# A second product with 512 moving columns and blockwise turned output, a mix moved forward, and a last step by halves

## What was changed

The second product of all experts but the last has the weights stationary and 512 slots moving: 24 matmuls instead of 48, with output features on the partitions. VectorE turns each bank in blocks of 32 x 32 into `yo` while the next expert runs, two squares of four move from VectorE to ScalarE, ScalarE's copy to `yo` goes, and the store is four transfers, each of 32 partitions, with pieces of 32 elements. The last expert keeps the old form. After the experts, the difference and mix for pair RA + 1 stand ahead of the first use of the experts' output. In the last step both halves have a bank each and go through tanh, sum and store one by one.

```diff
             def store(e, u):
                 sp.wait_ge(o_ready, (e + 1) * 2)
-                sp.dma_start(yrows[bass.ds(e * C, C), :].rearrange("(s p) d -> p s d", p=P),
-                             yo[:, u, :, :]).then_inc(y_out[u], 16)
+                for i in range(4):
+                    sp.dma_start(yrows[bass.ds(e * C, C), :].rearrange("(j a) (o i c) -> i a o j c", a=Q, i=4, c=Q)[i],
+                                 yo[i * Q:(i + 1) * Q, u, :, :].rearrange("a s d -> a (s d)")
+                                 .rearrange("a (o j c) -> a o j c", o=K, c=Q)).then_inc(y_out[u], 16)
...
                 for f in range(FT):
                     pe.wait_ge(hid_lo, e * FT + f + 1)
-                    for s in range(ST):
+                    for o in range(0 if last else K):
+                        for a, b in ((HI, HI), (HI, LO), (LO, HI)):
+                            mm = pe.matmul(OB[2 * u + o][:, :], wvr[:, u, b, f, o * P:(o + 1) * P], hidr[:, a, f, :],
+                                           start=f == 0 and (a, b) == (HI, HI), stop=f == FT - 1 and a == LO)
+                    for s in range(ST if last else 0):
...
-                single3(t + 1, q, 1, REC)
-                step3(t + 1, q, 1, REC)
+                last3(t + 1)
...
             def expert(e, u, sent, ahead, last=False):
...
+                relu(e, 0)
...
+                wait_past(act, o_mm, e)
+                relu(e, 1)
+                high_sq(e, 0)
+                square(e, 1)
+                relu(e, 2)
+                high_sq(e, 1)
+                relu(e, 3)
+                high_sq(e, 2)
+                square(e, 3)
+                high_sq(e, 3)
...
-                if last:
-                    act.wait_ge(o_half, 1)
-                else:
-                    act.wait_ge(o_mm, e + 1)
-                wait_past(act, y_out[u], sent * 16)
+                if not last:
+                    return
+                act.wait_ge(o_half, 1)
+                act.wait_ge(y_out[u], sent * 64)
...
+            def turn_out(e, u, o, sent):
+
+                dve.wait_ge(o_mm, e + 1)
+                wait_past(dve, y_out[u], sent * 64)
+                dve.transpose(yo[:, u, 2 * o:2 * o + 2, :].rearrange("p s d -> p (s d)"), OB[2 * u + o][:, :])\
+                   .then_inc(o_ready, 1)
+
             def expert(e, u, n, key=True, last=False):
...
+                square(e, 0)
+                if last:
+                    early_low(EARLY + 1)
+                if e > 0:
+                    turn_out(e - 1, 1 - u, 0, n - 1 + u)
+                low_sq(e, 0)
+                if e > 0:
+                    turn_out(e - 1, 1 - u, 1, n - 1 + u)
+                square(e, 2)
+                low_sq(e, 1)
+                low_sq(e, 2)
                 if not last:
                     turn_in(e + 1, 1 - u, n + u)
...
             low_xr(BRIDGE, 0, 1)
+            ahead_xr(RA)
             first_y(0)
...
             low_x2(2)
-            ahead_xr(RA)
```

More of the change, by code:

```diff
@@ L220, in build @@
         einT_mm, ein_hi, ein_lo = sem("einT_mm"), sem("ein_hi"), sem("ein_lo")
-        h_mm, rel_ready, sq_ready = sem("h_mm"), sem("rel_ready"), sem("sq_ready")
+        h_mm, rel_ready = sem("h_mm"), sem("rel_ready")
+        sq_even, sq_odd = sem("sq_even"), sem("sq_odd")
         hid_hi, hid_lo = sem("hid_hi"), sem("hid_lo")
@@ L236, in build @@
         g_mm, g_sig, gz_ready, pre_ready = sem("g_mm"), sem("g_sig"), sem("gz_ready"), sem("pre_ready")
-        wx_in = sem("wx_in")
+        wx_in, h3_last = sem("wx_in"), sem("h3_last")
         p3_mm, out_ready, last_stored = sem("p3_mm"), sem("out_ready"), sem("last_stored")
@@ L277, in split_of, with last_half @@
             return lambda c, k: tile[:, c, :, k, :]
+        def last_half(o):
+            return (bank[5], bank[7])[o][:, 0:B]
         wz = wm[:, U_Z, :, :]
@@ L469, in _ @@
                 store_x3(n, n % 2, n // 2)
-            for t in range(T - 2, T):
-                sp.wait_ge(out_ready, t - (T - 2) + 1)
-                sp.dma_start(out[:, t * W:(t + 1) * W], xs[:, at(t)]).then_inc(last_stored, 16)
+            sp.wait_ge(out_ready, 1)
+            sp.dma_start(out[:, (T - 2) * W:(T - 1) * W], xs[:, at(T - 2)]).then_inc(last_stored, 16)
+            for k in range(K):
+                sp.wait_ge(out_ready, 2 + k)
+                sp.dma_start(out[:, (T - 1) * W + k * B:(T - 1) * W + (k + 1) * B],
+                             xs[:, T * W + k * B:T * W + (k + 1) * B]).then_inc(last_stored, 16)
             sp.wait_ge(summed[0], 16 * (NP // 2))
@@ L476, in _ @@
             sp.wait_ge(stored[1], 16 * (NP // 2 - 1))
-            sp.wait_ge(last_stored, 32)
+            sp.wait_ge(last_stored, 48)
         @block.tensor
@@ L733, in single3, with last3 @@
                 prod32(step_of(banks[q], s), wx, lambda k: xs[:, t * W + W + k * B:t * W + W + (k + 1) * B], start=True)
+            def last3(t):
+                pe.wait_ge(x3_ready, t + 1)
+                for k in range(K):
+                    for o in range(K):
+                        pe.matmul(last_half(o), wx[:, k, o * P:(o + 1) * P], xs[:, t * W + W + k * B:t * W + W + (k + 1) * B],
+                                  start=k == 0, stop=False, skip_group_check=True)
+                pe.wait_ge(h3_ready, t + 1)
+                for o in range(K):
+                    for k in range(K):
+                        mm = pe.matmul(last_half(o), wm[:, L3_H, k, o * P:(o + 1) * P], h3[:, 2, half(k)],
+                                       start=False, stop=k == K - 1, skip_group_check=True)
+                    mm.then_inc(p3_mm, 1)
             def last_pair(t, q):
@@ L984, in high_sq @@
             def high_sq(e, f):
-                act.wait_ge(sq_ready, e * FT + f + 1)
+                act.wait_ge(sq_odd if f % 2 else sq_even, e * 2 + f // 2 + 1)
                 act.activation(hidr[:, HI, f, :], hsq[:, f % 2, :], ACT.Copy).then_inc(hid_hi, 1)
@@ L994, in high_on, with relu, square @@
                    .then_inc(xr_hi, 1)
-            def expert(e, u, sent, ahead, last=False):
[L997 to L1008, removed]
+            def relu(e, f):
+                act.wait_ge(h_mm, e * FT + f + 1)
+                wait_past(act, sq_odd if f % 2 else sq_even, e * 2 + f // 2)
+                act.activation(hrel[:, f % 2, :], HB[f % 2][:, :], ACT.Relu).then_inc(rel_ready, 1)
+            def square(e, f):
+                act.wait_ge(rel_ready, e * FT + f + 1)
+                wait_past(act, hid_lo, e * FT + f - 1)
+                act.activation(hsq[:, 1, :], hrel[:, 1, :], ACT.Square).then_inc(sq_odd, 1)
+            def expert(e, u, sent, ahead, last=False):
+                relu(e, 0)
+                if isinstance(e, int) and e == 7:
+                    high_on(EARLY, EARLY)
+                if last:
+                    act.wait_ge(value_lo, E)
+                    high_on(EARLY + 1, 0)
+                wait_past(act, o_mm, e)
[8 more added lines that the diff above has]
+                high_sq(e, 3)
                 if last:
@@ L1108, in last_pair @@
                 state3(t, q, 0, i)
-                state3(t + 1, q, 1, i, REC)
+                for k in range(K):
+                    act.wait_ge(p3_mm, T + k)
+                    act.activation(h3[:, 3, half(k)], last_half(k), ACT.Tanh, bias=vec[:, V_B3, k:k + 1])\
+                       .then_inc(h3_last, 1)
             def pair_c(n, q, i, ahead):
@@ L1430, in _ @@
             dve.wait_ge(x1_ready, T)
-            TT = bank[0:2]
+            TT, OB = bank[0:2], bank[4:8]
             def low_in(e):
@@ L1451, in turn_in, with square @@
                        .then_inc(einT_mm, 1)
-            def expert(e, u, n, key=True, last=False):
[L1455 to L1465, removed]
+            def square(e, f):
+                dve.wait_ge(rel_ready, e * FT + f + 1)
+                wait_past(dve, hid_lo, e * FT + f - 1)
+                dve.tensor_tensor(hsq[:, 0, :], hrel[:, 0, :], hrel[:, 0, :], ALU.mult).then_inc(sq_even, 1)
+            def turn_out(e, u, o, sent):
[3 more added lines that the diff above has]
+                   .then_inc(o_ready, 1)
+            def expert(e, u, n, key=True, last=False):
+                square(e, 0)
+                if last:
+                    early_low(EARLY + 1)
[7 more added lines that the diff above has]
+                low_sq(e, 2)
                 if not last:
@@ L1478, in _ @@
             expert(1, 1, 0)
[L1479 to L1482, removed]
+            for e in range(2, E - 2):
                 if e == 5:
@@ L1514, in _ @@
             early_low(EARLY + 4)
-            dve.wait_ge(y_out[0], 16 * (E // 2))
+            dve.wait_ge(y_out[0], 64 * (E // 2))
             dve.wait_ge(y_half, 16)
-            dve.wait_ge(y_out[1], 16 * (E // 2))
+            dve.wait_ge(y_out[1], 64 * (E // 2 - 1) + 16)
             dve.tensor_scalar(leak[:, :], vec[:, V_AL, :], -1.0, 1.0, ALU.mult, ALU.add).then_inc(leak_ready, 1)
@@ L1627, in _ @@
```

(14 more changed lines are left out.)

## The program it belongs to

```python
x = x + gru(cond, x)               # 64 steps, three gates
x = x + experts(x, ids, cond)      # 16 experts of 512 slots
x = x + gated_state(cond, x)       # h = tanh(h*leak + sigmoid(h Wh + x Wz + b) * x)
x = x + rnn(x, cond)               # h = tanh(h Wh + x Wx + b)

# in experts
h = jnp.square(jax.nn.relu(jnp.einsum('ecd,edf->ecf', expert_in, w_key)))
expert_out = jnp.einsum('ecf,efd->ecd', h, w_value)
y = out_pad[slot].reshape(B, T, D)
r = jax.nn.sigmoid(jnp.einsum('btd,ed->bte', xr, w_recept))
return r * y
```

## The kernel as it stood

| | |
|---|---|
| median of three runs | 768.46 us (768.4 to 769.05) |
| profiled execution | 768.36 us, span 766.6 us |
| TensorE busy | 755.0 us, 98% |
| VectorE busy | 629.1 us, 82% |
| ScalarE busy | 508.3 us, 66% |
| share of the chain: second product, first product of the experts | 12%, 11% |
| experts' matmuls on the chain, first and last start | 334.56 us, 508.36 us |

### Its profile

One profiled execution on the slowest core, in us unless ns is written; L12 is line 12 of the kernel. 1 busy time (PEld: TensorE's weight loads), 2 busy tenths in 40 slices (PEclk: granted clock), 3 DMA queues, 4 the chain that ended last, 5 costly groups with the idle time before them and its releaser, 6 DMA issues.

```text
span 766.6 us, 18468 instructions
## 1 busy us (share of the span) xinstructions
PE 755.0 (98%) x6078; PEld 733.1 (96%) x6078; DVE 629.1 (82%) x1453; ACT 508.3 (66%) x1222; POOL 224.5 (29%) x233
## 2 busy tenths in 40 slices
PE   8999999999999999999999999999999999999996
PEld 8999999999999999999999999998999999999996
DVE  5788777777777777868898999897899888888883
ACT  6455655555555556677777777765788777776773
POOL 2111664333333333400000000007433434444311
PEclk9999999999999999999999999999999999999999
DMA  9956675463333333257666666613586877889954
GB/s 330 336 141 173 177 191 144 123 174 98 82 82 82 82 83 82 77 147 215 165 185 201 183 173 192 165 56 97 132 189 153 174 170 164 185 198 202 183 108 70
DMA packets 177719, 118.12 MB, mean 154 GB/s; under 512 B 128002, under 2 KB 153097, under 8 KB 177538
## 3 DMA queue, kind: packets, MB, share of 16 engines
q1 hardware_dynamic: 166626, 91.96, 44.2%
q0 software_dynamic: 10608, 24.77, 15.0%
q10 hardware_dynamic: 432, 0.79, 0.3%
HBM read 61.12 MB, written 56.49 MB: 153 GB/s over the span
## 4 chain that ended last, share of the span: by engine, by line
PE 91%; DVE 4%; DMA 2%; ACT 1%; issue 1%; SPq 0%; DVEq 0%; ACTq 0%; POOLq 0%
PE bank L493 36%; PE bank L514 31%; PE bank L652 12%; PE bank L638 11%; DMA wsrc<-smats 1%; DMA ein<-rows 1%; DMA rows<-ein,slot_i 0%; DVE pre L1559 0%; DVE xs L1548 0%; DVE wr_g L1215 0%; ACT h L1083 0%; DVE rr L1529 0%; DVE x3s L1215 0%; DVE pos L1203 0%; DVE bank L1239 0%
## 5 line engine op out<-in xcount | busy, mean ns | idle before, releaser
L493 PE MATMUL bank<-h,wm 128*128 128x128 f32 x2032 | 251.0, 277 | 0.5 <-ACT h L1077 0.3
L493 PEld LDWEIGHTS bank<-h,wm 128*128 128x128 f32 x2032 | 237.5, 192 | 3.0 <-ACT h L1077 0.8
L514 PE MATMUL bank<-xsp,wr_g 128*128 128x256 f32 x1152 | 166.6, 289 | 0.3 <-DVE wr_g L1215 0.2
L514 PEld LDWEIGHTS bank<-xsp,wr_g 128*128 128x128 f32 x1152 | 144.3, 189 | 0.7 <-DVE wr_g L1215 0.4
L1711 POOL DMA_INDIRECT yrow<-yrows,slot_i x64 | 69.2, 1081 | 218.7 <-DMA yrows<-yo 191.5
L1662 POOL TENSOR_TENSOR xs<-xs,h 128x256 f32<-128x256 f32 x63 | 45.5, 723 | 185.7 <-DVE h L1399 177.7
L652 PEld LDWEIGHTS bank<-wvr,hidr 128*128 128x128 f32 x768 | 94.3, 192 | 1.2
L652 PE MATMUL bank<-wvr,hidr 128*128 128x256 f32 x768 | 94.7, 283 | 0.0
L638 PE MATMUL bank<-einr,wkr 128*128 128x512 f32 x384 | 90.1, 390 | 0.0
L638 PEld LDWEIGHTS bank<-einr,wkr 128*128 128x128 f32 x384 | 71.1, 188 | 14.1
L1671 POOL DMA_INDIRECT rows<-ein,slot_i x64 | 75.7, 1182 | 14.6 <-issue 11.5
(11 more groups left out here) (168 smaller groups left out, 1222.4 us busy)
## 6 DMA issues: line engine op xcount, KB each, us to landing
rows<-zeros SPq DMA_DIRECT2D x4, 2048.0 KB
wkv<-w_key SPq DMA_DIRECT2D x16, 512.0 KB, 4.3
wkv<-w_value SPq DMA_DIRECT2D x16, 512.0 KB, 5.0
out<-xs SPq DMA_DIRECT2D x31, 256.0 KB, 3.9
out<-h POOLq DMA_DIRECT2D x31, 256.0 KB, 4.4
turned<-quad SPq DMA_DIRECT2D x244, 32.0 KB, 1.8
ein<-turned SPq DMA_DIRECT2D x61, 128.0 KB, 2.1
ein<-rows SPq DMA_DIRECT2D x60, 128.0 KB, 2.9
```

What stands on the lines that cost most here:

```text
L493: mm = pe.matmul(dst(o), w[:, k, o * P:(o + 1) * P], rhs(k), start=start and o == 0 and k == 0, stop=k == K - 1, skip_group_check=True)
L514: mm = pe.matmul(pair_of(bk)[:, o, :, :], wr_of(m)[:, m % 3, a, k, o * P:(o + 1) * P], rhs(b, k), start=not seeds and (o, k, a, b) == (0, ...
```

## Timing with the edit

New time over old: 1.0838, so slower.

The changed kernel takes 833.11 us, median of four runs (831.61 to 834.01), against 768.43 us before: a ratio of 1.0838, with a 95% interval of 1.0825 to 1.0851. It is 64.7 us slower. In the profiled executions the span grew from 766.6 to 832.0 us.

The account below looks back on a forecast made before the run. TensorE was taken to bound the experts before the change; afterwards late weights would cost 44 us (13 loads at 3.4 us) and swallow TensorE's saving. Likeliest 811 us against 768.43 us before, range 783 to 845.

Parts of the forecast that it names:

- TensorE's own gain: Second product of 15 experts: 24 matmuls of 512 columns instead of 48 of 256 save about 0.28 us each, 4.2 us.
- What was to absorb a part of the delay: Experts: 1.8 us the weights' load has to spare, and some 2 us on ScalarE where the output copy was.
- The store's start: SyncE's queue: an expert's output store can start only near 463.5 us, about 4.1 us later than before.
- The issue of the store: SyncE: four transfers with 128-byte pieces estimated at 2 to 6 us to issue.
- The value's landing: Weights' load: the value lands 5.0 us after its issue; small pieces ahead in the queues add an unsized amount.
- The turn: Experts, 13 loads of weights: each turn an estimated 3.4 us longer than before, costing 44 us.
- The seam and the last step: Behind the experts, moving the mix takes about 0.7 us off VectorE's gate; ending the last step by halves saves about 0.4 us.
- The strongest way to the other side: Experts: small pieces issue and land fast, weights come in time, 4.2 + 0.7 + 0.4 us off, about 763 us; faster: chance 0.12.

## Review

### Why the prediction was right in direction and range, and where its sizes were off

The main cause is the place of the store in SyncE's queue. VectorE now turns an expert's output in the middle of the next expert, so the store can start only there, and the weights' load that follows it in the queue goes out too late. This repeats in every turn: the value's arrival releases the key's high part on ScalarE, that the ReLU behind it, that the squares and the turned output on VectorE, that the store, and the end of its issue the next load of weights. With the load put ahead of the store and nothing else changed, the kernel took 762.95 us instead of 833.11 us, against 768.08 us for the kernel before in that comparison.

Two rows of the kernel before, a key's high part and the next expert's first ReLU, serve for the comparison below:

```profile
456.16 1.06 ACT L828 ACTIVATE wkr<-wkv 128x1024 fp32r<-128x1024 f32 x1
...
459.43 0.60 ACT L1000 ACTIVATE hrel<-bank 128x512 f32<-128x512 f32 x1 [0.30 <-PE bank L638]
```

- TensorE's own gain, forecast as 0.28 us for each of 15 experts, 4.2 us in all: right. It was hidden behind the waits, and came out when the load was put ahead: the experts then took 175.3 us instead of 179.6 us, 4.3 us less. The changed kernel itself swallowed it, as forecast.
- What was to absorb a part of the delay, 1.8 us by which the value was there ahead of its use and some 2 us on ScalarE, where the output's copy goes: right. The first ReLU now begins 0.97 us behind the start of the key's high part (462.15 - 461.18) instead of 3.27 us (459.43 - 456.16), 2.3 us sooner. The 1.8 us are used up: in all 13 turns ScalarE waits for the value, 79.0 us in all.
- The store's start, forecast about 4 us later than before: right for the path, a little small in size. The forecast's 463.5 us lies 4.1 us behind the first ReLU of the kernel before. In the changed kernel it is 4.7 us in one turn (462.15 to 466.89 us), and 4.6 us on average over twelve turns (4.1 to 4.9 us). VectorE has the key's low part (1.23 us) to do ahead of its first square, because the late key brings it there, and in the longer turns one or two instructions for the next layers as well.
- The issue of the store, estimated at 2 to 6 us: measured 3.03 us, no more than the 3.31 us of the four transfers of half as many pieces from which it was estimated.
- The value's landing, taken as 5.0 us with an addition for the small pieces that was given no number: measured 6.5 us (median from 404 to 500 us). With rows of 1 KB in the same place it was 5.0 us again.
- The turn, from one value's load to the next, forecast 3.4 us longer over 13 loads, 44 us: this is the term that was mis-sized. The turn took 16.51 us instead of 11.23 us, 5.3 us longer, and 13 times 5.3 us is 69 us; the experts grew by 67.9 us. With the issue at the measured 3.0 us the forecast's own terms give only 2.9 us: the load goes out 6.7 us later (4.1 us for the start, 3.0 for the issue, 0.3 to the key's load, less the 0.7 of before), and 1.8 and 2 us of that are absorbed. Most of the missing 2.4 us is the value's landing, 6.7 us on average over the chain's 13 loads instead of 5.0 us, the addition that had no number. The path to the store gives 0.2 us on balance, and the way from the end of the store's issue to the value's load 0.4 us, where the forecast went by a single turn: the gap ahead of the key's load is 0.26 and 0.69 us by turns before the change, 0.35 and 0.70 us after it. So 811 us became 833 us, within the range of 783 to 845.
- The seam and the last step, forecast 0.7 and 0.4 us: the last step gave 0.4 us, as forecast. All that lies behind the experts became 2.0 us shorter, so 1.6 us are left for the seam, about double, and no run divides them. With the load ahead of the store it became 1.1 us shorter (761.0 - 509.65 = 251.4 us against 252.5 us), which is the sum forecast.
- The strongest way to the other side, weights that come in time and about 763 us: it did not happen here, but its time was right for the condition. With the load ahead of the store the kernel took 762.95 us, with the small pieces as slow to issue as ever (3.13 us).

How far the pieces count depends on the order. Behind them in the queue, the weights suffer: with rows of 1 KB in the same place (which puts the output's rows elsewhere, and serves for the time alone) the time was 797.53 us, 35.6 us less than with the pieces. Ahead of them, pieces of 128 bytes or rows of 1 KB make 762.95 or 762.6 us, no difference that can be told. The lateness needs no pieces either: the kernel before, with its store held back to the middle of the next expert and its loop over the experts written out, took 799.4 us.

The Trainium skill's page "DMA: Bandwidth & Descriptors", section Specifications, puts the smallest transfer that runs at line rate at 512 bytes. The runs agree in kind: with the load ahead of the store, the DMA engines were busy 0.79 of the same 96 us with pieces of 128 bytes and 0.67 with rows of 1 KB. By that rule alone the store would have been slow wherever it stood; the time followed it only where the weights waited behind.

### What to carry to other kernels

When a change moves a piece of work to a later point, look at what its output releases, and at what stands behind that in an in-order queue: here a store that nobody needed soon held back a load that was needed next. Ahead of a wait for late work, put the issues whose conditions are already met. And take the room of a load, here the 1.8 us by which the value was there ahead of its use, as part of the cost of a change: beyond it the wait feeds itself each turn, and a saving elsewhere, here 0.28 us an expert, can't show. The loop has a second link of the same kind, which no run moved: on ScalarE the high part of the key after next stands ahead of the next expert's ReLU.

### What the runs showed of the hardware

TensorE's granted clock was 0.90 on average from 345 to 565 us in the changed kernel, and 1.00 in the same stage before (345 to 503 us). The timeline shows the two halves of an expert's first product; the second half comes after the wait for ReLU:

```profile
457.12 2.90 PE L648 MATMUL bank<-einr,wkr 128*128 128x512 f32 x12
462.78 4.43 PE L648 MATMUL bank<-einr,wkr 128*128 128x512 f32 x12 [2.76 <-ACT hrel L1027]
...
472.69 2.88 PE L648 MATMUL bank<-einr,wkr 128*128 128x512 f32 x12
479.09 5.49 PE L648 MATMUL bank<-einr,wkr 128*128 128x512 f32 x12 [3.51 <-ACT hrel L1027]
...
494.55 3.02 PE L648 MATMUL bank<-einr,wkr 128*128 128x512 f32 x12 [1.77 <-ACT hrel L1027]
```

The same twelve matmuls took 2.88 us with no pause ahead of them and 3.02 us after an idle time of 1.77 us, both at a granted clock of 1.00 (2.4 GHz). After an idle time of 3.51 us they took 5.49 us, at 0.50 (from 479.2 to 484.5 us), the lower level of 1.2 GHz. After 2.76 us they took 4.43 us: the clock was 1.00 from 462.9 to 464.0 us and 0.50 from 465 to 467 us, so it fell when TensorE was already at work again. The Trainium skill's page "TensorE: Matmul & The Clock Gate", Part 1, calls the throttled state the default that activity releases; these rows agree. Here it was a consequence and not the cause: no matmul is a link of the loop, and with 1 KB rows in the same queue the clock was 0.99 from 345 to 530 us while a turn still took 13.75 us.

The second thing not expected is how much issuing costs: four transfers of the same 128 KB each take SyncE 3.0 us with pieces of 128 bytes and 1.9 us with rows of 1 KB (2.9 us in one turn).
